# Earlier loads of the first plain blocks, maxima out of the Chebyshev layer, and a shuffled start in a four-layer graph kernel

## The diff under test

Five edits. The loads of plain blocks 0 and 1 wait for square unit 14 instead of 15, and the loads of blocks 2 to 7 also wait until both parts of block 0 have landed; blocks 4 to 7 still wait for unit 15. The two maxima left for the Chebyshev layer are gone from there: two more are done in layer 0, where the steps are also distributed anew. Three idle products (`warm(3)`) stand between the transposes and the values of each batch of the first pair. In the first pair, `weighted_inputs` and `weighted_sums` stand earlier. One exponential moves from square unit 15 to behind the first transposes' copies.

```diff
-        SQ_MAXIMA = (1, 2, 5, 7, 0, 0, 0, 2, 3, 7, 0, 3, 1, 2, 1, 0)
-        LAST_MAXIMA = {0: 1, 2: 1}
+        SQ_MAXIMA = (1, 2, 5, 7, 0, 0, 0, 2, 3, 7, 0, 3, 1, 3, 0, 0)
+        MAXIMA_BEFORE = 4 * NB - 2
...
# SyncE
-            sp.wait_ge(unit_ready, place["sq", 2 * NB - 1] + 1)
             sp.wait_ge(at_saved, 32 * NB)
             for n in range(NB):
+                sp.wait_ge(unit_ready, place["sq", 2 * NB - 2 + n // 4] + 1)
+                if n == 2:
+                    sp.wait_ge(plain_in[0], 16)
+                    sp.wait_ge(plain_lo_in[0], 16)
                 sp.wait_ge(plain_saved[n % 2], 32 * (n // 2 + 1))
                 sp.dma_start(at_lo[:, :, n * P:(n + 1) * P].bitcast(F32), plain_cols[1, n]).then_inc(plain_lo_in[n], 16)
...
# TensorE
                 transposes_x(0, s)
+                warm(3)
...
                 relation_hop(0, ib + 1)
+                if ib == 0:
+                    weighted_inputs(0)
                 relation_mix(0, ib)
                 relation_mix(0, ib + 1)
                 if ib == 0:
-                    weighted_inputs(0)
                     pe.wait_ge(att_in, 48)
                     ready(nc.tensor.transpose(ring[:, bank("wt"), 0:P], w1[:, 0:D], ident[:]), "wt")
+                    weighted_sums(0)
                     transposes_adj(4)
-                    weighted_sums(0)
...
# ScalarE
-                if u >= 13:
+                if u in (13, 14):
                     expo(S * NB + u - 13)
...
                     copy_t("t", p, t)
+                if p == 0:
+                    expo(base + 2)
...
# VectorE, layer 0
-                    if p == PAIRS - 1:
-                        maximum(S * (p - 3) + 1, 6, NB)
-                    maximum(S * (p - 2), 0, 6)
+                    maximum(S * (p - 2), 0, 7 if p == PAIRS - 2 else NB)
                 sums(p)
                 for ib in range(6):
                     relation(p, ib)
                 if p == 1:
                     cheb_weights()
                     conv_weights()
+                elif p == PAIRS - 2:
+                    maximum(0, 7, NB)
+                    maximum(1, 0, 1)
                 else:
-                    maximum(S * (p - 2), 6, NB)
-                if p == PAIRS - 1:
+                    maximum(S + 1, 0, 2)
                     block_low(0)
                 relation(p, 6)
-                if p > 1:
-                    maximum(S * (p - 2) + 1, 0, 2)
+                if p == PAIRS - 2:
+                    maximum(1, 1, 4)
+                if p == PAIRS - 1:
+                    maximum(S + 1, 2, 4)
                 relation(p, 7)
-                if p > 1:
-                    maximum(S * (p - 2) + 1, 2, 4)
                 if p == PAIRS - 2:
-                    maximum(S * (p - 2) + 1, 4, 6)
+                    maximum(1, 4, NB)
+                if p == PAIRS - 1:
+                    maximum(S + 1, 4, 6)
...
# VectorE, first pair of the Chebyshev layer
                     low(p, 0, ib)
-                    if p == 0:
-                        for k in range(LAST_MAXIMA.get(ib, 0)):
-                            maximum(begun // NB, begun % NB, begun % NB + 1)
-                            begun += 1
...
# GpSimd
+            def load_plain(n):
+                pool.wait_ge(unit_ready, place["sq", 2 * NB - 2 + n // 4] + 1)
+                if n == 0:
+                    pool.wait_ge(at_saved, 32 * NB)
+                    pool.wait_ge(mask_t_made, NB)
+                if n == 2:
+                    pool.wait_ge(plain_in[0], 16)
+                    pool.wait_ge(plain_lo_in[0], 16)
+                pool.wait_ge(plain_saved[n % 2], 32 * (n // 2 + 1))
+                pool.dma_start(at_hi[:, :, n * P:(n + 1) * P].bitcast(F32), plain_cols[0, n]).then_inc(plain_in[n], 16)
...
+                if u == 2 * NB - 2:
+                    load_plain(0)
+                    load_plain(1)
                 save_square(u)
...
-            pool.wait_ge(unit_ready, place["sq", 2 * NB - 1] + 1)
-            pool.wait_ge(at_saved, 32 * NB)
-            pool.wait_ge(mask_t_made, NB)
-            for n in range(NB):
-                pool.wait_ge(plain_saved[n % 2], 32 * (n // 2 + 1))
-                pool.dma_start(at_hi[:, :, n * P:(n + 1) * P].bitcast(F32), plain_cols[0, n]).then_inc(plain_in[n], 16)
+            for n in range(2, NB):
+                load_plain(n)
```

More of the change, by code:

```diff
@@ L230, in gnn_kernel @@
         SQ_SHIFT = {3: 3, 5: 4, 10: 5, 13: 6}
-        SQ_MAXIMA = (1, 2, 5, 7, 0, 0, 0, 2, 3, 7, 0, 3, 1, 2, 1, 0)
-        LAST_MAXIMA = {0: 1, 2: 1}
-        assert sum(SQ_MAXIMA) + sum(LAST_MAXIMA.values()) == 4 * NB + NB // 2
+        SQ_MAXIMA = (1, 2, 5, 7, 0, 0, 0, 2, 3, 7, 0, 3, 1, 3, 0, 0)
+        MAXIMA_BEFORE = 4 * NB - 2
+        assert MAXIMA_BEFORE + sum(SQ_MAXIMA) == B * NB
         def last_row(q, ib):
@@ L1502, in _ @@
                     conv_weights()
-                else:
-                    maximum(S * (p - 2), 6, NB)
-                if p == PAIRS - 1:
+                elif p == PAIRS - 2:
+                    maximum(0, 7, NB)
+                    maximum(1, 0, 1)
+                else:
+                    maximum(S + 1, 0, 2)
                     block_low(0)
                 relation(p, 6)
-                if p > 1:
-                    maximum(S * (p - 2) + 1, 0, 2)
+                if p == PAIRS - 2:
+                    maximum(1, 1, 4)
+                if p == PAIRS - 1:
+                    maximum(S + 1, 2, 4)
                 relation(p, 7)
-                if p > 1:
-                    maximum(S * (p - 2) + 1, 2, 4)
                 if p == PAIRS - 2:
-                    maximum(S * (p - 2) + 1, 4, 6)
+                    maximum(1, 4, NB)
+                if p == PAIRS - 1:
+                    maximum(S + 1, 4, 6)
             scores(0)
             scores(1)
-            begun = S * S * NB - NB // 2
+            begun = MAXIMA_BEFORE
             for u in range(2 * NB):
```

## The program it belongs to

```python
# layer 0: relation matrix from sums over features, plus the adjacency
res = si[:, :, None] + sj[:, None, :] + relation[None] * w_r + g_b
x = LN(x + einsum('bij,bjd->bid', res, x) @ weight + bias)
# layer 1: attention with a leaky relu, masked where adj <= 0
h = x @ w
e = where(adj > 0, leaky_relu(h@a_src [:, :, None] + h@a_dst [:, None, :], 0.2), -inf)
x = LN(x + softmax(e, -1) @ h)
# layer 2: x, adj^T-hops of order 1 and 2 (each used twice), times Theta
x = LN(x + relu(concat(x, x1, 2*A^T x1 - x, ...) @ Theta1 + bias))
# layer 3: adj-hops of order 1, 2, 3, times the weights
x = LN(x + einsum('bnik,iok->bno', hops, weight_1))
```

## Baseline

| | |
|---|---|
| median of 3 executions | 864.97 us (864.69 to 866.09) |
| the profiled execution | 868.83 us, span 866.8 us |
| TensorE busy | 848.0 us, 98% |
| VectorE busy | 560.0 us, 65% |
| ScalarE, GpSimd busy | 287.4 us, 180.0 us |
| chain that ended last | TensorE 77%, VectorE 15%, ScalarE 4%, DMA 2% |
| TensorE waited for DMA at L748 (first Chebyshev rows) | 3.1 us, once |
| TensorE waited for ScalarE at L607 (values, first pair) | 1.8 us, twice |
| TensorE waited for VectorE at L646 (relation rows) | 1.1 us, once |

### Profiler output for the unedited kernel

How to read it: one execution, slowest core, us unless ns; L and a number is a source line. 1 busy time by engine, 2 the same in 40 slices (tenths; PEclk the granted TensorE clock), 3 DMA queues, 4 the chain that set the end, 5 groups by cost and what they waited for, 6 DMA issues and landing times.

```text
span 866.8 us, 14954 instructions
## 1 busy us (share of the span) xinstructions
PE 848.0 (98%) x6119; PEld 796.0 (92%) x6119; DVE 560.0 (65%) x1374; ACT 287.4 (33%) x588; POOL 180.0 (21%) x238
## 2 busy tenths in 40 slices
PE   8999999999999989999999999999999999999996
PEld 7999999989888889999999999999988889888885
DVE  4567589999899985777686769551433343335555
ACT  5142625364161342425443544352123223210000
POOL 4134325241242430231022102210110000002222
PEclk9999999999999989999999999999999999999999
DMA  7532323164667497100210000000950000490123
GB/s 268 133 135 111 134 98 123 50 218 172 241 225 278 170 298 200 50 26 2 73 48 28 2 1 2 1 2 1 261 130 0 1 1 1 116 251 23 29 70 97
DMA packets 80595, 88.09 MB, mean 102 GB/s; under 512 B 3760, under 2 KB 68336, under 8 KB 79504
## 3 DMA queue, kind: packets, MB, share of 16 engines
q1 hardware_dynamic: 70144, 53.32, 21.1%
q0 software_dynamic: 9664, 33.69, 11.0%
q10 hardware_dynamic: 720, 0.13, 0.1%
HBM read 54.53 MB, written 32.60 MB: 101 GB/s over the span
## 4 chain that ended last, share of the span: by engine, by line
PE 77%; DVE 15%; ACT 4%; DMA 2%; issue 1%; POOL 1%; POOLq 0%; SPq 0%; DVEq 0%; ACTq 0%
PE ring L748 16%; PE ring L646 11%; PE ring L772 10%; PE ring L809 9%; PE att L697 9%; PE ring L717 3%; DVE r_plain L1330 3%; DVE r_plain L1333 3%; PE ring L711 3%; DVE unwanted_plain L1311 2%; PE ring L607 2%; PE ring L673 2%; PE ring L784 2%; PE ring L655 2%; PE ring L795 2%
## 5 line engine op out<-in xcount | busy, mean ns | idle before, releaser
L748 PE MATMUL ring<-r,at_hi 128*128 128x256 f32 x1024 | 194.0, 290 | 3.1 <-DMA at_hi<-plain_kept 3.1
L748 PEld LDWEIGHTS ring<-r,at_hi 128*128 128x128 f32 x1024 | 160.7, 194 | 3.3 <-DMA at_hi<-plain_kept 3.3
L748 PE MATMUL ring<-r,at_lo 128*128 128x256 f32 x512 | 145.9, 285 | 0.0
L697 PE MATMUL att<-h_ext_plain,r_plain 128*128 128x129 f32 x1024 | 122.2, 276 | 1.9 <-ACT r_plain L1035 1.6
L697 PEld LDWEIGHTS att<-h_ext_plain,r_plain 128*128 128x128 f32 x1024 | 118.2, 192 | 3.5 <-ACT r_plain L1035 3.0
L1035 ACT ACTIVATE r_plain<-r_plain,e_d 128x1024 f32<-128x1024 f32 x64 | 73.4, 1150 | 102.6 <-DVE r_plain L1333 102.6
L748 PEld LDWEIGHTS ring<-r,at_lo 128*128 128x128 f32 x512 | 98.9, 193 | 0.0
L646 PE MATMUL ring<-r,at_hi 128*128 128x256 f32 x512 | 94.3, 286 | 1.3 <-DVE xq L1292 1.1
L1613 POOL TENSOR_TENSOR neg_m<-mv,minus_t 128x8 f32<-128x8 f32 x24 | 13.0, 540 | 360.3 <-DVE mv L1360 173.1
L1311 DVE CUSTOM_DVE_ANT_0 unwanted_plain<-r_plain 128x1024 bf16<-128x1024 bf16 x64 | 84.5, 1321 | 1.4
L772 PE MATMUL ring<-at_hi,r 128*128 128x512 f32 x256 | 82.2, 395 | 0.4
(11 more groups left out here) (152 smaller groups left out, 1452.3 us busy)
## 6 DMA issues: line engine op xcount, KB each, us to landing
r_plain<-shift_row SPq DMA_DIRECT2D x8, 1024.0 KB, 5.6
plain_kept<-r POOLq DMA_DIRECT2D x16, 512.0 KB, 4.6
square_kept<-r POOLq DMA_DIRECT2D x32, 256.0 KB, 3.6
r_plain<-in_adj_dram SPq DMA_DIRECT2D x8, 512.0 KB, 8.7
transposed_kept<-at_hi POOLq DMA_DIRECT2D x8, 512.0 KB, 4.4
transposed_kept<-at_lo POOLq DMA_DIRECT2D x8, 512.0 KB, 5.0
r_plain<-dst_row SPq DMA_DIRECT2D x8, 512.0 KB, 4.1
r_plain<-in_adj_dram POOLq DMA_DIRECT2D x8, 512.0 KB, 5.8
```

What stands on the lines that cost most here:

```text
L697: last = nc.tensor.matmul(att[:, k0, k * (D + 1):(k + 1) * (D + 1)], pt(g)[:, (b0 + k) * P:(b0 + k + 1) * P], h_ext[:, b % S, jb, :], star ...
L748: nc.tensor.matmul(ring[:, b, 0:S * D], a[:, jb, ib * P:(ib + 1) * P], z(hop, lo)[:, jb, :], start=(jb == 0 and n == 0), stop=False)
```

## Timing with the edit

New time over old: 0.9975, so close to no change.

The kernel after takes 863.27 us (median of 12 executions, 862.41 to 864.55), the kernel before 865.5 us in the same comparison (12 executions, 863.38 to 867.02). The ratio is 0.9975, 95% interval 0.9966 to 0.9984: about 2.2 us faster. The two traces differ by three times as much, 866.8 us of span against 860.3 us, and that gap is the question of this study. Neither is of a usual execution: the traced one of the kernel before (868.83 us) is slower than all 12 above, the traced one of the kernel after (862.41 us) is the fastest of its 12.

A forecast was written before the change was run, and what follows sets the result against it. The prediction took TensorE to set the time almost everywhere, so a change counts only where TensorE waits. Its terms summed as 865.0 - 4.0 - 0.7 + 0.9 = 861.2 us, range 858.5 to 864.6.

The forecast's parts named there:

- The first Chebyshev row: Layer 2's start: loads issued some 9 us sooner remove TensorE's 3.06 us wait and low clock; 4.0 of 5.9 us won.
- What stands behind the wait: First Chebyshev row: next attention tile needs its exponential, VectorE awaits the last square's store; TensorE still waits about 2 us.
- Two fewer maxima in the second layer may add a little: Second layer, VectorE: two fewer maxima there may add a little to the 4.0 us; no size given.
- The start: Kernel start: row term moved up and idle products before the values together win 0.7 us in all.
- The row term's move: Kernel start: the row term moved up should take away TensorE's wait of 1.1 us.
- The idle products: Kernel start: they fill two 0.9 us waits, three last 1.4 us; cost 0.5 us unless they raise the pace earlier.
- The last pair of layer 0: First layer, VectorE: one more maximum and shift arithmetic before the last pair's values, batch 2's maxima wait; 0.9 us lost.
- The rival: First Chebyshev row: early loads delay square stores, TensorE waits over 3 us at 0.50; 867 us; slower by over 0.2%: 0.07.

The follow-up runs named there:

- second trace of before: The kernel before run and traced once more with no edit: median 864.76 us against 864.82, ratio 1.0001; the traced execution took 864.91 us.
- second trace of after: The kernel after run and traced once more with no edit: median 862.99 us against 864.54 for the kernel before, ratio 0.9978; traced execution 863.18 us.

## Looking back

### Why the prediction was right, and too large in its main term

The forecast was 861.2 us from 865.0, a gain of about 4. The direction and the range held; the measured gain is 2.2 us (ratio 0.9975, 0.9966 to 0.9984), and 1.6 us in a second comparison (862.99 against 864.54). The main cause of what was measured is the start of the kernel. Two traces of ordinary executions, one of each kernel, show the stages: TensorE is 1.6 us sooner behind the first pair of layer 0, loses 1.0 us in the later pairs of that layer, and wins 1.2 us in the first pair of layer 2. In the times, with the idle products taken out and the row term put back to its old place, the kernel after takes 864.35 us instead of 862.99, so the start is worth 1.4 of the 1.6 us there. Loads and maxima together, against a kernel before of 864.54 us, bring 0.2 us net: what they win in layer 2 (1.1 us in that kernel's trace) goes for the most part into layer 0, where the maxima were moved (0.6 us).

These prices don't add up one by one. The same start in the kernel before, with nothing else changed, gave a ratio of only 0.9992 (0.9981 to 1.0002), and the kernel after with the loads at their old place one of 1.0000 (0.9990 to 1.0011). So the start's gain shows in the median only where the loads come early as well. The fastest execution with the start alone did keep all of its 1.9 us; why the others didn't was not traced.

- **The first Chebyshev row, booked at "about 5.9 us" with "4.0 us won": the mis-sized term.** A wait of 3.06 us for the first plain block and a clock of 0.50 behind it were read from one execution and taken for all. That execution took 868.83 us against a median of 864.97; the table of times already said that it was 4 us long. A second trace of the unchanged kernel has a wait of 1.40 us and no fall. Of 71 executions 21 have a mean clock of 0.996 or less and take 866.2 us, against 864.4 us for the 43 at 0.998 or more. If those 21 are the ones with a fall, it is worth 1.8 us in three executions of ten, some 0.55 us on average (an estimate: only one fall was traced, and 17 of 44 executions had the low mean clock on one chip, 4 of 27 on another). The early loads take that sign away: 1 of 56 executions with them has a mean clock of 0.996 or less.
- **What stands behind the wait.** The forecast saw that the attention tiles would hold TensorE next, since VectorE waits for the last square's store, but took off only 2 us. In a usual execution that was nearly all of it. The first pair of layer 2 took 90.26 us in the second trace of before and 88.62 us in the first of after, so that place gave 1.6 us, 1.2 us in the second trace of after, and 1.1 us in the trace of the kernel after with the old start.
- **"Two fewer maxima in the second layer may add a little": wrong in kind.** The maxima are steps of VectorE over the attention scores, and getting them out of layer 2 goes with the loads. With the loads alone the kernel took 865.37 us against 864.82: the early loads moved VectorE's first split from 306.82 to 308.16, and two maxima stood behind it. With maxima and start alone, the loads at their old place, it took 864.51: VectorE then waited 3.52 us for the store and the load wait stayed at 1.8 us. Only in traces with both do the scores start 1.1 to 1.6 us sooner, and in three of the four. In the fourth the last store came late and the scores start as before. Start and loads with the maxima left in layer 2 were not run, so whether they are a condition there too is not shown.
- **The start, forecast 0.7 us, measured 1.4 us.** The row term's move did what was said: the wait of 1.14 us before the third relation row shrank to 0.26 us. Taking it back in the kernel without idle products costs 1.0 us (863.39 against 864.35). The idle products were booked as a loss of 0.5 us "unless they raise the pace earlier" (1.1 less 0.5 would be 0.6, not 0.7); they raise it. The values' 16 products took 2.02 us instead of 3.80. In the times that is little, 0.4 us (863.39 without them, 862.99 with them, intervals that overlap). One reason can be read: once TensorE is ahead it waits 1.0 us for VectorE at the adjacency transposes, a wait that the kernel before doesn't have.
- **The last pair of layer 0, forecast a loss of 0.9 us: right in size.** From the values of pair 1 to the squares the traces have 121.92 us before and 122.80 after, and 0.60 us of that is a new wait for VectorE at the values.
- **The rival,** 867 us because early loads hold up the square stores, was true in its first half. VectorE's wait for a square store was 4.39 us, where it was 0.9 and 1.1 us in the two traces of before; part of that is time in which the maxima used to run. With the loads alone, the maxima still in the way, the kernel was 0.55 us slower in the median (ratio 1.0005, 0.9996 to 1.0014, so not clear of noise), and the clock did not fall.

That the time still fell by more than the noise is in part luck: the term that should have carried the forecast gave 1.1 to 1.6 us of its 4.0 in the traces of usual executions, and one that was counted at 0.7 us gave twice that.

As to the stores, the Trainium skill ("DMA: Bandwidth & Descriptors", section "Queues, rings and completion order") says that each DMA engine takes turns between the queue rows that have work for it, packet by packet. The rows fit that but don't single it out: in the first trace of the kernel after the high part of block 0, issued at 296.19 us, lands 8.24 us later, and the square stores issued at 300.86 and 303.90 us fall into that time. How much of the delay is order within GpSimd's own queue, and how much is the share taken by the other queue, was not separated.

### What to carry to other kernels

Before a wait is priced, set the traced execution beside the median: if it is some microseconds longer, the wait on its page is that of a bad execution, and the same kernel traced once more says what a usual one costs. A wait for a load can hide a second engine that would have been late anyway, so ask what it was doing in that time and what it was waiting for. An edit that brings nothing alone can be what the gain of another needs, so take each edit out of the finished kernel as well as adding it to the old one. Work that was put into another engine's idle time is free only as long as the store or load that made the idle time stays where it is.

### What the runs showed of the hardware

- The full pace at the start does not come at the same time in every execution. The first 16 products of the values (timeline of TensorE):

In the second trace of the kernel before:

```profile
7.44 3.75 PE L607 MATMUL ring<-w,r_plain 128*128 128x130 f32 x16 [0.87 <-ACT r_plain L959]
```

In the trace of the kernel after with the old start:

```profile
7.37 2.02 PE L608 MATMUL ring<-w,r_plain 128*128 128x130 f32 x16 [0.87 <-ACT r_plain L960]
```

TensorE's work up to there is the same in both, yet one runs at about half the pace of the other. In four traces of five without idle products the pace was the slow one, in four of four with them the full one. The Trainium skill ("TensorE: Matmul & The Clock Gate", section "What's actually happening") says that what watches TensorE's activity runs freely and isn't reset when a kernel starts, and that the moment of the change varies by 0.5 us for that reason; the cause would fit, but the spread here is over 3 us: the full pace is there at 7.37 us in one trace and not before about 11 us in the other.

- Waits of 1.40, 1.76 and 2.21 us at the first Chebyshev row left the clock at 1.00. In the one of 3.06 us it fell some 0.9 us before the wait's end, and it stayed at 0.50 (1.2 GHz) for 6.8 us, the last 5.9 of them with TensorE at work.
